# A fused transformer kernel on one core: set-up of the second attention spread over the first rounds, input loads reordered

## The edit

- x of batch 0 is loaded first, then the mixing vectors; W_r, W_k, W_v and Wq are issued by ScalarE. The first mix waits for these alone; the transposes of the other five weights come behind the first token transposes.
- The bfloat16 split of batch 0 moves from GpSimd to VectorE. That of batch 1 stays on GpSimd, with its ScalarE part ahead of a norm.
- The focus set-up moves off the end of the prologue into rounds 0 and 1 on VectorE, TensorE and ScalarE; Wk and Wv have a buffer of their own till then.
- GpSimd makes mask rows, masks and half masks behind steps of the first mixes.
- The loads of the expert weights w1 and w2 come behind the operands of batches 0 and 1.

```diff
+            load_x("first_x_in", 0, 1)
+            for j, name in ((MU_R, "L0_ffn_mu_r"), (MU_K, "L0_ffn_mu_k"), (LNA, "L1_attn_lna_w")):
+                load("mixing_in", col(j), a[name].rearrange("(p o) -> p o", o=1))
             load("weights_in_max_in", w_nat[:, 0:3, :], a["L0_attn_w_qkv"].rearrange("(s o) c -> o s c", s=3))
-            load_x("weights_in_max_in", 0, 1)
-            for j, name in ((4, "L0_ffn_W_r"), (5, "L0_ffn_W_k"), (6, "L0_ffn_W_v"), (3, "L0_attn_w_proj"),
-                            (7, "L1_attn_Wq"), (8, "L1_attn_Wo")):
+            for j, name in ((3, "L0_attn_w_proj"), (8, "L1_attn_Wo")):
...
-            sp.wait_ge(sem("consts"), MASK_CONSTS)
-            load("loaded", w1[:, :, :], a["L1_ffn_W1"].rearrange("e h f -> h e f"))
-            load("loaded", w2[:, :, :], a["L1_ffn_W2"].rearrange("e (t p) h -> p (e t) h", p=P))
...
             causal_operands(0, 0, 0)
             causal_operands(1, 1, 0)
+            load("loaded", w1[:, :, :], a["L1_ffn_W1"].rearrange("e h f -> h e f"))
+            load("loaded", w2[:, :, :], a["L1_ffn_W2"].rearrange("e (t p) h -> p (e t) h", p=P))
             causal_steps(sp, causal_round)
...
             mix_step(mix1(0), norm1(0))
-            masks()
+            mask_rows()
             mix_square(mix1(0))
...
-            causal_parts(0)
+            half_masks()
             mix_step(mix1(2), norm1(2))
-            causal_last_parts(0)
...
+            for j, name in ((4, "L0_ffn_W_r"), (5, "L0_ffn_W_k"), (6, "L0_ffn_W_v"), (7, "L1_attn_Wq")):
+                act.dma_start(w_nat[:, j, :], a[name]).then_inc(sem("mixing_in"), 16)
             act.preload_act_table_set("natural_log_exp_and_others")
...
+            causal_parts(1)
             token_norm(norm1(3), mv, lnv, rstd)
-            causal_parts(1)
...
+            pe.wait_ge(sem("mixing_in"), MIXING_IN)
+            squares(SQUARE_ORDER[0])
...
+            pe.wait_ge(sem("setup_scalar"), 1)
+            tokens_t("T", norm1(0), y, MIX_BANK[2], NT)
+            pe.wait_ge(sem("weights_in_max_in"), LOTS["weights_in_max_in"])
+            squares(SQUARE_ORDER[1])
+            squares(SQUARE_ORDER[2])
+            ffn_hidden(mix1(0), 2)
...
+            def causal_split(f):
+                dve.wait_ge(sem("part_hi"), f + 1)
+                tt(rest[:, :, :], qk32[:, :, :], parts[:, :, 0, :], ALU.subtract).then_inc(sem("part_rest"), 1)
+                dve.wait_ge(sem("part_rest"), f + 1)
+                hold()
+                dve.tensor_copy(parts[:, :, 1, :], rest[:, :, :]).then_inc(sem("part_mid"), 1)
+                dve.wait_ge(sem("part_mid"), f + 1)
+                tt(parts[:, :, 2, :], rest[:, :, :], parts[:, :, 1, :], ALU.subtract).then_inc(sem("parts_ready"), 1)
...
+            def focus_setup(n, hp):
+
+                if not isinstance(n, int):
+                    return
+                if (n, hp) == (0, 0):
+                    centre(block_w[:, 1, :])
+                if (n, hp) == (0, 1):
+                    centre(block_w[:, 0, :])
+                if (n, hp) == (0, 2):
+                    bias_rows()
+                if (n, hp) == (0, 3):
+                    centre(rows[:, R_LQ, :])
+                    centre(rows[:, R_LK, :])
+                if (n, hp) == (0, 6):
+                    value_bias()
+                if (n, hp) == (1, 0):
+                    temperatures()
+                if (n, hp) == (1, 4):
+                    query_scales()
+                if (n, hp) == (1, 7):
+                    path_choice()
...
             dve.wait_ge(sem("consts"), FIRST_CONSTS)
-            dve.wait_ge(sem("weights_in_max_in"), LOTS["weights_in_max_in"])
+            dve.wait_ge(sem("first_x_in"), LOTS["first_x_in"])
             front_norm(0)
             ln_apply("T", norm1(0), of_x(0), of(y), NT, mv, rstd)
+            dve.wait_ge(sem("mixing_in"), MIXING_IN)
             mix_inputs(mix1(0))
...
             front_normed(2)
+            causal_split(0)
+            mix_gated(mix1(1), 3)
             dve.wait_ge(sem("consts"), MASK_CONSTS)
...
-            for row in (block_w[:, 0, :], block_w[:, 1, :], rows[:, R_LQ, :], rows[:, R_LK, :]):
-                per = row.rearrange("p (h d) -> p h d", h=H)
-                link(red(hvar[:, 0:H], per, AX.X, ALU.add))
-                link(stt(per, hvar[:, 0:H].unsqueeze(2).broadcast_to([P, H, HD]), -1.0 / HD, per, ALU.mult, ALU.add))
-            link(ts(rows[:, R_BQ, :], rows[:, R_BQ, :], SC, None, ALU.mult))
-            link(ts(bv_rep[:, :], ones[:, :], col(BV), None, ALU.mult))
-            dve.nop().then_inc(sem("setup_vector"), 1)
-            dve.wait_ge(sem("setup_tensor"), 7)
-            link(tt(v_bias[:, :], ps_q[:, 1, 0:P], rows[:, R_LV, :], ALU.add))
-            link(dve.memset(c1(CW), float(max(min(T, 256), MIN_SIZE))))
-            temperatures()
```

More of the change, by code:

```diff
@@ L219, in macaron_kernel @@
         w_nat = e_buf[1].rearrange("p a (b c) -> p (a b) c", c=C)
+        w_focus = vp_all[:, B - 1, :].rearrange("p (a c) -> p a c", c=C)
         o_sb = sb("o_sb", [P, H // HG, T])
@@ L316, in macaron_kernel @@
         SQUARES = [ps_m[:, 1, :], ps_k[:, 1, :], ps_o[:, 0, :]]
+        SQUARE_ORDER = (1, 0, 2)
+        MIXING_IN = 7 * 16
         HALVES = (((3, 4), ((0, 3), (4, 0))), ((1, 4), ((0, 1), (2, 2))))
@@ L534, in load_x @@
                      a["L0_attn_x"].rearrange("b (t p) c -> p (b t) c", p=P)[:, b0 * NT:b1 * NT, :])
+            load_x("first_x_in", 0, 1)
+            for j, name in ((MU_R, "L0_ffn_mu_r"), (MU_K, "L0_ffn_mu_k"), (LNA, "L1_attn_lna_w")):
+                load("mixing_in", col(j), a[name].rearrange("(p o) -> p o", o=1))
             load("weights_in_max_in", w_nat[:, 0:3, :], a["L0_attn_w_qkv"].rearrange("(s o) c -> o s c", s=3))
-            load_x("weights_in_max_in", 0, 1)
-            for j, name in ((4, "L0_ffn_W_r"), (5, "L0_ffn_W_k"), (6, "L0_ffn_W_v"), (3, "L0_attn_w_proj"),
-                            (7, "L1_attn_Wq"), (8, "L1_attn_Wo")):
+            for j, name in ((3, "L0_attn_w_proj"), (8, "L1_attn_Wo")):
                 load("weights_in_max_in", w_nat[:, j, :], a[name])
-            for j, name in ((MU_R, "L0_ffn_mu_r"), (MU_K, "L0_ffn_mu_k"), (LNA, "L1_attn_lna_w")):
-                load("weights_in_max_in", col(j), a[name].rearrange("(p o) -> p o", o=1))
             load_x("near_x_in_stored", 1, 4)
@@ L548, in _ @@
                 load("vectors_in_max_out", per_head[:, j - R_LQ, :], on_all(a[name], [[1, HD]]))
-            for j, name in ((9, "L1_attn_Wk"), (10, "L1_attn_Wv")):
-                load("vectors_in_max_out", w_nat[:, j, :], a[name])
+            for j, name in enumerate(("L1_attn_Wk", "L1_attn_Wv")):
+                load("vectors_in_max_out", w_focus[:, j, :], a[name])
             load("vectors_in_max_out", b1_nat[:, :], a["L1_ffn_b1"].rearrange("e (t p) -> (e t) p", p=P))
@@ L561, in _ @@
             load_x("far_x_in_window_in", 4, B)
-            sp.wait_ge(sem("consts"), MASK_CONSTS)
-            load("loaded", w1[:, :, :], a["L1_ffn_W1"].rearrange("e h f -> h e f"))
-            load("loaded", w2[:, :, :], a["L1_ffn_W2"].rearrange("e (t p) h -> p (e t) h", p=P))
-            assert LOTS["loaded"] == 32
             def hold():
@@ L728, in _ @@
             causal_operands(1, 1, 0)
+            load("loaded", w1[:, :, :], a["L1_ffn_W1"].rearrange("e h f -> h e f"))
+            load("loaded", w2[:, :, :], a["L1_ffn_W2"].rearrange("e (t p) h -> p (e t) h", p=P))
+            assert LOTS["loaded"] == 32
             causal_steps(sp, causal_round)
@@ L842, in _, with mask_rows @@
             select(ident_b[:, :], ALU.not_equal, 1.0, 0, [[-1, P]], 1)
[L844 to L848, removed]
+            def mask_rows():
+                select(mask_q[:, :], ALU.is_ge, MASKED, 0, [[0, 2], [-1, P]], 1)
+                select(mask_k[:, :], ALU.is_ge, MASKED, 0, [[0, 2], [1, P]], -1)
+                for j in range(3):
+                    select(k_const[:, :], ALU.not_equal, 1.0, -(ROW_MAX + 2 * j), [[0, T]], 1)
+                    select(sel_l[:, :], ALU.not_equal, 1.0, -(ROW_MAX + 2 * j + 1), [[0, P]], 1)
             def masks():
@@ L982, in _ @@
             mix_add(mix1(0), 0)
-            half_masks()
+            masks()
             mix_square(mix1(1))
             mix_gate(mix1(1))
-            causal_parts(0)
+            half_masks()
             mix_step(mix1(2), norm1(2))
-            causal_last_parts(0)
             mix_add(mix1(1), 1)
@@ L1308, in causal_out, with focus_weights, query_scales @@
                 copy(o_t[:, :], ps_m[:, 1, 0:T]).then_inc(sem("A_otc"), 1)
+            def focus_weights():
+                act.wait_ge(sem("setup_tensor"), 7)
+                for j, w in enumerate((W_K1, W_V1)):
+                    last = act.activation(w_t[:, w, :], MIX_BANK[1][:, j * P:(j + 1) * P], ACT.Copy, scale=col(LNB))
+                last.then_inc(sem("setup_scalar"), 1)
+            def query_scales():
```

(84 more changed lines are left out.)

## What the kernel has to compute

```python
def mix(x):                     # "ffn" of layer 0, run before and after the causal attention
    xr, xk = mu_r*x + (1-mu_r)*x_prev, mu_k*x + (1-mu_k)*x_prev     # on layernormed x
    return sigmoid(xr @ W_r.T) * (square(relu(xk @ W_k.T)) @ W_v.T)
def causal(x):                  # attention of layer 0
    q, k, v = split_heads(x @ w_qkv.T)
    return softmax(causal_mask(q @ k.T * HD**-0.5)) @ v @ w_proj.T
def focus(x):                   # attention of layer 1, up to three passes
    q, k, v = ln(x)*lna @ Wq.T + bq, ln(x)*lnb @ Wk.T, ln(x)*lnb @ Wv.T + bv
    repeat: scores from ln(q @ lq_w.T + lq_b), ln(k @ lk_w.T + lk_b), over temp; q += out; temp += 0.005
    return attn @ Wo.T + bo
# layer 1 also has a mixture of 8 experts, top 2, before and after focus (L1_ffn_W1, L1_ffn_W2)
```

## Baseline

| | |
|---|---|
| median of three runs | 1373.71 us (1372.26 to 1373.77) |
| profiled execution, its time and its span | 1369.53 us, 1367.8 us |
| busy share of the span: TensorE (PE), VectorE (DVE), ScalarE (ACT), GpSimd (POOL) | 89%, 67%, 62%, 39% |
| first matmul of the prologue | 8.38 us |
| first score matmul of the causal rounds | 51.86 us |

### One profiled run, no edit

How to read it: one execution, slowest core, us unless ns; L and a number is a source line. 1 busy time by engine, 2 the same in 40 slices (tenths; PEclk the granted TensorE clock), 3 DMA queues, 4 the chain that set the end, 5 groups by cost and what they waited for, 6 DMA issues and landing times. The chain is left out here.

```text
span 1367.8 us, 36731 instructions
## 1 busy us (share of the span) xinstructions
PE 1217.5 (89%) x12275; PEld 781.6 (57%) x12275; DVE 920.0 (67%) x2874; ACT 842.2 (62%) x1549; POOL 533.9 (39%) x817
## 2 busy tenths in 40 slices
PE   4689899898759999999889988999899997999998
PEld 3456566566537777777544433444344443767876
DVE  3578888887746874677677745666766665677444
ACT  3467777776433344443677877899787885333543
POOL 6366766766430040401344433344333331032344
PEclk9799999999959999999999999999999999999999
DMA  6323323324204022111545544445434441001332
GB/s 162 93 66 93 97 58 104 92 64 106 53 7 139 3 76 84 55 32 52 142 120 155 151 126 113 144 137 141 126 111 126 122 119 39 1 28 41 102 115 85
DMA packets 113582, 125.77 MB, mean 92 GB/s; under 512 B 14988, under 2 KB 90020, under 8 KB 113450
## 3 DMA queue, kind: packets, MB, share of 16 engines
q1 hardware_dynamic: 110378, 117.82, 30.6%
q0 software_dynamic: 3072, 6.30, 1.5%
HBM read 79.89 MB, written 44.05 MB: 91 GB/s over the span
## 5 line engine op out<-in xcount | busy, mean ns | idle before, releaser
L1469 ACT ACTIVATE e_buf<-ps_q 128x1024 f32<-128x1024 f32 x192 | 196.9, 1026 | 58.0 <-PE ps_q L2194 57.7
L2207 PE MATMUL ps_o<-e_buf,v_st 128*32 128x256 f32 x3072 | 210.7, 393 | 5.1 <-POOL v_st L1081 4.2
L1469 ACT ACTIVATE e_buf<-ps_k 128x1024 f32<-128x1024 f32 x192 | 197.0, 1026 | 7.5 <-PE ps_k L2194 7.4
L2054 PEld LDWEIGHTS ps_o<-w,e_buf 128*128 128x128 f32 x1280 | 152.2, 193 | 13.1 <-issue 12.0
L2054 PE MATMUL ps_o<-w,e_buf 128*128 128x128 f32 x1280 | 158.4, 277 | 0.0
L2622 DVE TENSOR_REDUCE mx<-ps_q 128x10 f32<-128x640 f32 x128 | 104.9, 820 | 45.0 <-PE ps_q L1752 44.1
L1290 ACT ACTIVATE e_buf<-ps_k 128x768 f32<-128x768 f32 x128 | 103.0, 805 | 46.2 <-PE ps_k L1764 45.3
L2207 PEld LDWEIGHTS ps_o<-e_buf,v_st 128*32 128x32 f32 x3072 | 81.5, 110 | 76.6 <-issue 40.3
L940 POOL TENSOR_SCALAR_AFFINE_SELECT e_buf<-e_buf 128x512 f32<-128x512 f32 x128 | 85.6, 669 | 89.8 <-ACT e_buf L1290 86.9
L1385 ACT ACTIVATE e_buf<-ps_q,b_t 128x512 f32<-128x512 f32 x80 | 54.6, 685 | 90.5 <-PE ps_q L2046 86.7
L1385 ACT ACTIVATE e_buf<-ps_k,b_t 128x512 f32<-128x512 f32 x80 | 54.0, 685 | 71.0 <-PE ps_k L2046 67.6
(11 more groups left out here) (392 smaller groups left out, 2746.5 us busy)
## 6 DMA issues: line engine op xcount, KB each, us to landing
k_st<-scr_x SPq DMA_DIRECT2D x128, 256.0 KB
q_st<-scr_q SPq DMA_DIRECT2D x256, 96.0 KB
scr_q<-parts SPq DMA_DIRECT2D x64, 192.0 KB, 2.0
scr_x<-parts SPq DMA_DIRECT2D x48, 192.0 KB, 2.0
q_st<-scr_q SPq DMA_DIRECT2D x128, 64.0 KB
slots_in<-heads_out SPq DMA_DIRECT2D x3, 1536.0 KB
slots_out<-heads_out SPq DMA_DIRECT2D x18, 256.0 KB
heads_out<-slots_in SPq DMA_DIRECT2D x15, 256.0 KB
```

What stands on the lines that cost most here:

```text
L1469: act.activation(e_buf[g % 2][:, hp * 2 % HG:hp * 2 % HG + 2, :], (ps_q, ps_k)[hp % 2][:, :, :], ACT.Exp).then_inc(sem("fast_exp"), 1)
L2054: last = mm(ps_o[:, e % 2, t * P:(t + 1) * P], h_sb[e % 2][:, f, t * P:(t + 1) * P], w2[:, e * NF + f, :], start=f == 0, stop=f == NF - 1)
L2207: last = mm(ps_o[at:at + VW, p, low:low + T], v_st[p][:, kt, h, :], e_buf[g % 2][:, j, kt * T:(kt + 1) * T], start=g == 0 and kt == 0, sto ...
```

## Expected

The prediction took the kernel, where the change acts, as bound by a chain across engines, not a busy one. It summed 1373.7 - 10.9 - 4 - 2 + 2.5 to about 1359.5 us and predicted 1360, range 1355 to 1366.

## Timing with the edit

The edit saved 0.6% of the run time.

The changed kernel takes 1364.4 us in the median of 18 runs (1355.64 to 1372.99); the kernel before took 1373.17 in 18 runs (1366.51 to 1379.8). The ratio is 0.994 with a 95% interval of 0.9922 to 0.9957, which at 1373.17 is 5.9 to 10.7 us less. The profiled execution after took 1364.7 us, its span is 1363.0.

The account below looks back on a forecast made before the run.

Parts of the forecast that it names:

- The 10.9 us of set-up: Between batch 3's norm and the first score matmul: moving the focus set-up, which no round needs, takes 10.9 us off the path.
- the operands of batch 0 would be there in time: Before the first score matmul: batch 0's operands are no limit, their last reads being issued by 38.27 us.
- 4 us for the start: Start of the prologue: token transposes near 7.5 us instead of 11.74, so the whole prologue comes 4 us earlier.
- Counting nothing for the split of batch 0: Prologue: the split ends a microsecond or two sooner on VectorE but costs VectorE about as much; nothing counted.
- 2 us for a warmer TensorE: First rounds: without the set-up gap, TensorE starts fast instead of at clock 0.54, gaining about 2 us.
- 2.5 us charged for set-up inside the rounds: Rounds 0 and 1: some 8 us of set-up mostly fits VectorE's idle time; late row maxima cost 2.5 us.

## Looking back

### Why the prediction was right, and which of its terms were not

**The main cause.** The rounds start 12.1 us earlier (first score matmul 51.86 to 39.73 us), above all since the set-up of the later focus stage no longer stands ahead of them. 9.9 us come from moving it and 2.2 from the new start: with the set-up alone put back ahead of the rounds, the first score came at 49.63. Inside rounds 0 and 1 the moved set-up takes back about half of its 9.9 us. What remained was a median of 1364.4 us against 1373.2, 5.9 to 10.7 us less by the interval. With the set-up put back the median was 1368.0, 3.6 us above the changed kernel; whole times are too noisy to share out the rest.

**The 10.9 us of set-up, right.** The prediction read from the trace that VectorE's set-up between the last norm and the first score was the wait that ended last. In the changed kernel 0.8 us are left between the two, and the set-up put back costs 9.9. That the operands of batch 0 would be there in time was right too: with the expert weights loaded early again, their last reads were issued 2.4 us later and the first score still waited for VectorE, at 39.45.

**4 us for the start, wrong by half.** The prediction took the 4 us gained at the token transposes for the whole prologue. They were gained (11.74 to 7.60), but the norm of batch 3 ended only 2.1 us earlier (40.99 to 38.92). The trace shows two places where it went. On VectorE the split of batch 0 (2.3 us to its end at 26.64) and the block masks (1.5 us, to 28.42) stand in line ahead of the mix of batch 2, which started 2.3 us earlier (30.94 to 28.67). Most of that dip came back, as the mix steps behind it, no longer beside GpSimd's split, took 0.48 us instead of 1.27 and 0.94: the statistics of the norm of batch 3 started 3.5 us earlier, at 35.41. In the kernel before:

```profile
38.93 0.48 DVE L2567 BATCH_NORM_STATS2 st<-x 128x6 f32<-128x128 f32 x2
```

Then the norm itself lost 1.4 us. The change puts ScalarE's split of batch 1 ahead of its part of this norm; there ScalarE waits 1.18 us for TensorE, and VectorE waits for the norm 1.52 us instead of 0.59. VectorE's last step of it took 1.12 us instead of 0.60, beside GpSimd's split of batch 1. No run puts ScalarE's old order back alone, so this account rests on the traces. Counting nothing for the split of batch 0 was right: with it back on GpSimd the mix of batch 2 started at 28.73, as the masks then took 2.50 us.

**2 us for a warmer TensorE, wrong.** The rounds were expected to start at full clock once the set-up's gap was gone. The windows of the changed kernel show that they did not:

```profile
36.00:40.00 4.00, 0.98 (x9) 0.82 (x10) 1.87 (x5) 1.93 (x7) 2.71 (x4) 0.95 0.00 0
40.00:44.00 4.00, 3.26 (x38) 1.78 (x35) 2.41 (x5) 1.85 (x3) 1.85 (x3) 0.50 0.63 186
44.00:48.00 4.00, 4.00 (x30) 2.40 (x32) 3.35 (x10) 1.57 (x5) 1.67 (x3) 0.50 0.52 137
48.00:50.00 2.00, 2.00 (x29) 1.04 (x21) 0.45 (x3) 1.06 (x3) 1.10 (x2) 0.55 0.96 250
50.00:52.00 2.00, 1.78 (x28) 1.18 (x32) 1.72 (x6) 1.75 (x5) 0.64 (x1) 1.00 0.88 255
```

TensorE was busy 0.98 of the 4 us ahead of the rounds; the granted clock then stood at 0.50, which is 1.2 GHz, until about 50 us. The first four row maxima came 8.90 us apart in all (40.83 to 49.73), against 8.91 before (52.97 to 61.88). A shorter gap bought nothing: the prologue's end still leaves TensorE nearly idle. The size of the term was fair. At a clock of 1.00, in round 1 of the kernel with the set-up ahead of the rounds, the same way took 7.0 us (70.10 to 77.11), though that round carries other work beside it. The Trainium skill, page "TensorE: Matmul & The Clock Gate", section "What's actually happening", calls the lower level the default state, which activity releases; these windows agree, with 0.50 behind the nearly idle stretch and 1.00 from 50 us on.

**2.5 us charged for set-up inside the rounds, too little: it was about 5.4.** Round 0 lengthened by 0.8 us (20.17 against 19.37 with the set-up ahead of the rounds) and round 1 by 4.6 (23.47 against 18.85 with its steps moved behind the last round). The prediction compared idle time with work: VectorE had 6.6 us of 20 free. But that idle time was spread between row maxima that TensorE waits for, and the steps stood in front of a row maximum. In round 0 some 3.8 us of VectorE's steps, a few at a time, cost 0.8, TensorE's six set-up products included; in round 1 some 3.3 us cost 4.6. Part of that difference may lie in round 0's slow clock, which left VectorE more time. The timeline of VectorE in the changed kernel, round 1:

```profile
61.00 0.82 DVE L2648 TENSOR_REDUCE mx<-ps_q 128x10 f32<-128x640 f32 x1 [0.23 <-issue]
61.74 0.14 DVE L2764 COPY temps<-cols 128x1 f32<-128x1 f32 x1
...
63.68 0.16 DVE L2770 TENSOR_TENSOR temps<-temps 128x3 f32<-128x3 f32 x1
64.11 0.82 DVE L2648 TENSOR_REDUCE mx<-ps_q 128x10 f32<-128x640 f32 x1 [0.26 <-DVE temps L2770]
64.85 1.28 DVE L2618 SCALAR_TENSOR_TENSOR mix<-mix,cols,y_t 128x256 f32<-128x256 f32 x1
```

and TensorE behind it:

```profile
65.08 0.24 PE L1761 MATMUL ps_q<-mask_d,ident_b 64*64 64x128 bf16 x2 [0.83 <-DVE mx L2648]
...
66.96 1.22 PE L1710 MATMUL ps_m<-w_t,mix 128*128 128x128 f32 x4 [1.03 <-DVE mix L2619]
...
68.97 1.08 PE L1795 MATMUL ps_o<-e_buf,v_st 128*32 128x256 f32 x8
```

Seven temperature steps on one or three numbers per partition, each waiting for the one before, hold VectorE from 61.74 to 63.84. The next row maximum comes 3.11 us after the first one, 1.95 with these steps behind the last round: 1.2 us. TensorE then waits for scores and for the mix, is busy 1.14 of the 3 us from 64, and its clock falls to 0.50 from 67 to 70, so that the value matmuls take 1.08 us instead of 0.64. The way to the fourth row maximum takes 7.00 us instead of 4.70: 2.3 us more. The choice of a path, four steps ahead of round 2, costs another 1.1 (3.68 against 2.62). These three make the 4.6. That the clock falls for this reason is shown by taking the steps away: with them behind the last round it stood at 1.00 from 60 to 72. Ahead of the fourth row maximum of round 1 it fell to 0.50 in all three traces that have the steps there, and in none of the three that have not.

**The sum.** Taken from these differences: 9.9 and 2.2 off, nothing for the clock, 5.4 back, so 6.7 us less. At the last row maximum the two traces differ by 7.8 (380.54 and 372.74). Against the trace with the set-up ahead of the rounds, clock drops make rounds 1 and 2 of the kernel before 1.2 and 1.1 us longer, and round 3 of the changed kernel 1.0: 1.3 more before, roughly what is missing. That the change caused this is not shown. The median moved by 8.8, the profiled pair only by 4.8 (1369.53 to 1364.7); behind the last row maximum the traces of the five kernels that have the same work there take 986 to 994 us, so the last microseconds between trace and median can't be laid to a cause.

**Where luck helped.** The forecast's terms add up to 14.4 us less (1359.3, written as about 1359.5), the measured ones to 6.7. The prediction was too hopeful in all four: by 1.0 for the set-up, 1.8 for the start, 2.0 for the clock and 2.9 inside the rounds. 6.7 us alone would have given 1366.5, just outside the range; the time fell inside it by the other 2.1 us of the median, for which the prediction had no term.

**Not a way out: the same steps behind the rounds.** Moved there, round 1's steps made the rounds 4.7 us shorter and the time the same (1364.3 us), because VectorE is on the path at that place as well: 3.8 us of steps, 4.2 us of waiting TensorE.

### What to carry to other kernels

Work moved off one wait comes cheap only where each piece of it fits into one gap: set the moved chain's length, with the waits between its steps, against a single gap of the engine, not against the sum of its gaps. A gain at the start of a prologue has to be followed to its end, past every engine that the same change gave more to do or another order. And do not count on a warmer TensorE because it is idle for a shorter time: look how busy it is just ahead of the place.

### What the runs showed of the hardware that was not expected

A stall of TensorE in the middle of busy rounds can be paid twice. In the changed kernel, with about 2 us of idle time in the 3 us from 64 to 67, the clock was 0.50 in the next three; without the set-up steps it stayed at 1.00. Not every stall does this: with the steps behind the last round TensorE was busy 1.41 of the 3 us from 67, and with the set-up ahead of the rounds 0.55 of the 2 us from 96, and the clock stayed at 1.00 until 110 in both. Which stalls bring a drop stays open.

VectorE's instructions with two inputs in SBUF lasted longer beside GpSimd. The three products for the block masks, the same work each time, took 0.93 us before, when GpSimd was mostly idle, 1.53 in the changed kernel, and 2.50 when GpSimd's split ran alongside. The line of the kernel before:

```profile
26.12 0.93 DVE L3399 TENSOR_TENSOR e_buf<-block_mask,head_w 128x128 f32<-128x128 f32 x3
```

The Trainium skill, page "SBUF — State Buffer", section "Who interferes with whom", says that a VectorE instruction with two SBUF inputs contends with a GpSimd instruction that reads SBUF; these three durations agree. The mix step behind the late row maximum in round 1 shows the same: 1.28 us as it met GpSimd's split of batch 2, 0.47 where the set-up steps were gone.
